# Weighting the experts' products in PE's turn, by a diagonal matrix, instead of on DVE

## What was changed

DVE now multiplies silu and upward part alone, two blocks in one instruction. ACT makes four diagonal matrices per expert, one for each block of tokens, by copying the identity with a scale per partition (the token's share); they stand in `spread`, which has two buffers. PE turns `hb` by a float32 matmul against the diagonal matrix where it had a transpose against the identity. ACT's new step stands behind the silu of the expert's second half, and a new semaphore goes from it to PE.

```diff
--- before.py
+++ after.py
@@ -394,6 +394,7 @@
         wtok = sb("wtok", [P, NB, EXPERTS])
         wsec = sb("wsec", [P, NB, EXPERTS])
         sg = sb("sg", [P, NB, C])
+        spread = [sb(f"spread{n}", [P, NB, P]) for n in range(2)]
         hb = [sb(f"hb{n}", [P, NB, C]) for n in range(2)]
         hT = sb("hT", [P, T])
 
@@ -501,6 +502,7 @@
         weights_ready = sig("weights_ready", 1)
         gu_psum = sig("gu_psum", 2 * EXPERTS)
         silu_done = sig("silu_done", 2 * EXPERTS)
+        share_spread = sig("share_spread", EXPERTS)
         h_ready = sig("h_ready", 2 * EXPERTS)
         hT_psum = sig("hT_psum", EXPERTS)
         hT_ready = sig("hT_ready", EXPERTS)
@@ -778,8 +780,10 @@
                 pe.wait_ge(h_ready, at(h_ready, b, 2 * e + 2))
                 if e:
                     pe.wait_ge(hT_ready, at(hT_ready, b, e))
-                transposes([o_ps[:, blk(t)] for t in range(NB)], [hb[e % 2][:, t, :] for t in range(NB)],
-                           cf("ident32"), hT_psum)
+                pe.wait_ge(share_spread, at(share_spread, b, e + 1))
+                for t in range(NB):
+                    last = nc.tensor.matmul(o_ps[:, blk(t)], hb[e % 2][:, t, :], spread[e % 2][:, t, :], start=True, stop=True)
+                last.then_inc(hT_psum, 1)
 
             def expert_out(b, previous, e):
                 pe.wait_ge(hT_ready, at(hT_ready, b, e + 1))
@@ -1339,10 +1343,10 @@
                 dve.wait_ge(silu_done, at(silu_done, b, 2 * e + half + 1))
                 if e >= 2:
                     dve.wait_ge(hT_psum, at(hT_psum, b, e - 1))
-                for t in (2 * half, 2 * half + 1):
-                    last = nc.vector.scalar_tensor_tensor(hb[e % 2][:, t, :], sg[:, t, :], wtok[:, t, e:e + 1],
-                                                          gu_bank(e)[:, 256 * t + C:256 * t + 256], ALU.mult, ALU.mult)
-                last.then_inc(h_ready, 1)
+                two = slice(2 * half, 2 * half + 2)
+                nc.vector.tensor_tensor(hb[e % 2][:, two, :], sg[:, two, :],
+                                        gu_bank(e)[:, :].rearrange("p (t w) -> p t w", t=NB)[:, two, C:2 * C],
+                                        ALU.mult).then_inc(h_ready, 1)
 
             def maxima0(b, first, n):
                 qb, heads = MAX_TILES0[n]
@@ -1622,6 +1626,15 @@
                 nc.scalar.activation(sg[:, two, :], gu_bank(e)[:, :].rearrange("p (t w) -> p t w", t=NB)[:, two, 0:C],
                                      ACT.Silu).then_inc(silu_done, 1)
 
+            def spread_share(b, e):
+                if e == 0:
+                    act.wait_ge(weights_ready, at(weights_ready, b, 1))
+                else:
+                    act.wait_ge(hT_psum, at(hT_psum, b, e - 1))
+                for t in range(NB):
+                    last = nc.scalar.activation(spread[e % 2][:, t, :], cf("ident32"), ACT.Copy, scale=wtok[:, t, e:e + 1])
+                last.then_inc(share_spread, 1)
+
             def expert_copy(b, e):
                 act.wait_ge(hT_psum, at(hT_psum, b, e + 1))
                 if e:
@@ -1706,6 +1719,8 @@
                         values_in0(b)
                     elif name in ("expert_in0", "expert_inn"):
                         expert_silu(b, *k)
+                        if k[1]:
+                            spread_share(b, k[0])
                     elif name == "expert_turn0":
                         expert_copy(b, k)
                     elif name == "turn_maxima0":
@@ -1772,6 +1787,7 @@
             values_in0(0)
             expert_silu(0, 0, 0)
             expert_silu(0, 0, 1)
+            spread_share(0, 0)
             turn(0, None, 1)
             act.wait_ge(weights_loaded, 16 * N_WEIGHTS)
             by_feature(1, wqk1[:, :])
```

## The computation

```python
router_logits = x_flat @ router_w + router_b
topk_weights, topk_indices = jax.lax.top_k(router_logits, k=2)
topk_weights = softmax(topk_weights)
...
activated = silu(sorted_tokens @ we_gate[e]) * (sorted_tokens @ we_up[e])
ff_out = (activated @ we_down[e]) * sorted_weights[:, None]
output_flat = zeros_like(x_flat).at[sorted_token_idx].add(ff_out)
```

## The kernel as it stood

| | PE | DVE | ACT | POOL |
|---|---|---|---|---|
| busy in the whole span, us | 535.4 (83%) | 454.1 (70%) | 272.2 (42%) | 117.7 (18%) |
| busy from 255 to 266 us, of 11 us | 9.14 | 6.86 | 4.91 | 2.24 |
| busy from 266 to 277 us, of 11 us | 10.87 | 9.91 | 4.24 | 0.00 |
| busy from 277 to 288 us, of 11 us | 10.62 | 8.56 | 5.37 | 0.00 |
| share of the chain that ended last | 49% | 28% | 8% | 1% |

### Profiler output for the unedited kernel

How to read it: one execution, slowest core, us unless ns; L and a number is a source line. 1 busy time by engine, 2 the same in 40 slices (tenths; PEclk the granted TensorE clock), 3 DMA queues, 4 the chain that set the end, 5 groups by cost and what they waited for, 6 DMA issues and landing times.

```text
span 646.1 us, 11602 instructions
## 1 busy us (share of the span) xinstructions
PE 535.4 (83%) x4469; PEld 357.5 (55%) x4469; DVE 454.1 (70%) x1148; ACT 272.2 (42%) x508; POOL 117.7 (18%) x214
## 2 busy tenths in 40 slices
PE   4896797898789899897888898997898895667686
PEld 3685334776556346775556346784565253445454
DVE  3698594689876785689777795788856556687531
ACT  4321484441243586440333785441343781402232
POOL 2610162100200163000200262000200561000200
PEclk9999598999999899999999999999999797867768
DMA  6510103033000104033000103040000000230000
GB/s 190 146 43 18 52 2 97 2 93 99 3 4 2 52 2 116 1 108 85 3 4 1 53 2 114 26 124 29 1 4 3 2 3 16 64 111 3 0 4 16
DMA packets 19830, 27.31 MB, mean 42 GB/s; under 512 B 3008, under 2 KB 18880, under 8 KB 19008
## 3 DMA queue, kind: packets, MB, share of 16 engines
q1 hardware_dynamic: 17664, 25.54, 13.6%
q10 hardware_dynamic: 2112, 1.05, 0.6%
HBM read 18.25 MB, written 7.93 MB: 41 GB/s over the span
## 4 chain that ended last, share of the span: by engine, by line
PE 49%; DVE 28%; ACT 8%; issue 8%; DMA 4%; POOL 1%; SPq 1%; ACTq 0%; DVEq 0%; POOLq 0%
PE gu_ps L773 5%; DVE negm L1430 5%; PE o_ps L858 4%; DVE negm L1353 4%; PE scores L841 4%; PE scores L991 3%; PE y_ps L792 3%; PE scores L974 2%; PE gu_ps L700 2%; PE scores L819 2%; PE scores L979 2%; PE o_ps L1020 2%; DMA qs<-negT 2%; ACT probs L1674 2%; PE scores L995 2%
## 5 line engine op out<-in xcount | busy, mean ns | idle before, releaser
L1818 POOL TENSOR_SCALAR_AFFINE_SELECT probs<-probs 128x128 f32<-128x128 f32 (+2 forms) x176 | 69.2, 399 | 134.2 <-ACT probs L1637 128.9
L1637 ACT ACTIVATE probs<-scores 128x512 f32<-128x512 f32 (+1 forms) x176 | 84.5, 574 | 17.0 <-PE scores L841 16.9
L1674 ACT ACTIVATE probs<-scores 128x1024 f32<-128x1024 f32 x44 | 44.6, 1024 | 78.8 <-PE scores L995 69.6
L1353 DVE TENSOR_REDUCE negm<-scores 128x1 f32<-128x512 f32 (+3 forms) x113 | 69.8, 664 | 9.3 <-PE scores L821 8.6
L1430 DVE TENSOR_REDUCE negm<-scores 128x4 f32<-128x768 f32 (+1 forms) x56 | 54.2, 991 | 16.8 <-PE scores L979 15.9
L773 PE MATMUL gu_ps<-wgu,xnT 128*128 128x256 f32 x224 | 58.7, 388 | 1.2 <-issue 1.2
L1845 POOL TENSOR_TENSOR probs<-probs,const 128x1024 f32<-128x1024 f32 x8 | 18.9, 2385 | 219.6 <-ACT probs L1674 219.6
L841 PE MATMUL scores<-qs,ks 99*128 99x512 bf16 (+3 forms) x256 | 50.8, 328 | 8.6 <-DVE kparts L1278 4.7
L858 PE MATMUL o_ps<-probs,vaug 128*16 128x128 f32 (+3 forms) x512 | 48.3, 474 | 1.7 <-ACT oraw L1593 1.5
L1622 ACT ACTIVATE sg<-gu_ps 128x256 f32<-128x256 f32 x56 | 21.5, 384 | 66.4 <-PE gu_ps L773 63.5
L974 PE MATMUL scores<-mask_qk,constb 128*128 128x384 bf16 (+1 forms) x112 | 43.2, 386 | 3.7 <-DVE negm L1430 3.5
(11 more groups left out here) (226 smaller groups left out, 1064.4 us busy)
## 6 DMA issues: line engine op xcount, KB each, us to landing
dq<-qparts SPq DMA_DIRECT2D x8, 384.0 KB, 2.5
qs<-dq SPq DMA_DIRECT2D x8, 384.0 KB
dk<-kparts SPq DMA_DIRECT2D x4, 528.0 KB, 2.9
ks<-dk SPq DMA_DIRECT2D x4, 528.0 KB
qs<-dq SPq DMA_DIRECT2D x8, 256.0 KB
dk<-kparts SPq DMA_DIRECT2D x4, 384.0 KB, 2.5
ks<-dk SPq DMA_DIRECT2D x4, 384.0 KB
ks<-dk SPq DMA_DIRECT2D x4, 352.0 KB
```

The lines of the kernel that those rows point to most:

```text
L1353: nc.vector.tensor_reduce(negm[0][:, qb, heads[0]:heads[0] + k], src, AX.X, ALU.max, negate=True).then_inc(max_done[0], 1)
L1637: nc.scalar.activation(half_probs(n)[:, 0:w], score_banks[n % 4][:, 0:w], ACT.Exp, scale=SCALE).then_inc(exp_done[0], 1)
L1674: nc.scalar.activation(probs[n % RING][:, :], scores[SCORE_TILES1.index(("exp1", n)) % 2][:, :], ACT.Exp, scale=SCALE).then_inc(exp_done[1 ...
L1818: nc.gpsimd.affine_select(diagonal, diagonal, [[0, len(heads)], [1, P]], ALU.is_ge, 0.0, base=0, channel_multiplier=-1).then_inc(later_zer ...
```

## Measured

Slower: a run takes 2.5% more time than it did.

The changed kernel takes 661.32 us (median of 4 runs, 660.05 to 665.19) against 645.59 us before: 1.0249 times the time, with a 95% interval of 1.0204 to 1.0294. The profiled execution took 661.81 us, with a span of 660.1 us at a mean granted clock of 0.916.

What follows compares the result with a forecast made beforehand. The prediction took PE to bound the experts' stretches: 9.5 us of PE's 14.4 us extra, less some 3 us from DVE's shorter products, with ACT's copies hidden, gave 6.5 us more, from 647.6 to 654 us, range 645 to 664 us.

Steps and rivals of the forecast that it cites:

- A product costs PE 0.45 us more per turn than transposes: Experts' turn of hb on PE: four float32 products 0.89 us against four transposes 0.44 us; over 32 turns 14.4 us more.
- Two thirds of PE's 14.4 us reach the end, 9.5 us: Experts' stretches: of PE's 14.4 us extra for 32 turns, two thirds, 9.5 us, was taken to lengthen the run.
- DVE's shorter product pays some 3 us: Experts' multiplication on DVE: one 256-column instruction saves 0.18 us 64 times, 11.5 us, mostly beside PE; some 3 us shows.
- the rival: Experts' stretches: DVE, not PE, paces; PE's extra time hides, half of DVE's 11.5 us shows, 642 us; no separate chance given.
- ACT's four copies are hidden, with a few tenths lost now and then: After each expert's second silu: at most 1.3 us of copies fit where ACT idled 1.46 us in a middle expert.
- The sum and the chances: Whole kernel: 6.5 us slower, 647.6 to 654 us; chances 0.06 faster by over 2%, 0.70 within, 0.24 slower by over 2%.

## Review

### Why the forecast of 654 us was in its range and still too low

**The main cause, in short.** The change costs 15.7 us (645.6 to 661.3 us). In the profiles (one execution of each kernel) it lies in the experts' stretches, one for each batch, from the layer-norm statistics ahead of them to the addition of the experts' sum; they grew by 16.7 us in all. The largest part is PE's second instruction: with the product against the diagonal matrix in place of the transposes, each expert's turn takes 0.89 us of PE instead of 0.44 us, on the engine that paces the experts. This adds 11.6 to 11.8 us to the four stretches beside DVE's shorter product, and 9.3 us alone. ACT's copies add 8.3 to 8.5 us; beside the product 6.9 of the 8.3 us lie in the first two batches. DVE's shorter product gives back 0.9 us beside the product on PE and 3.4 us beside transposes. Put in one after the other, DVE's part, then PE's, then ACT's, they are -3.4 + 11.8 + 8.3 = 16.7 us. Some 2.6 us of ACT's part are a fall of TensorE's clock in the first batch that did not come in every execution: that stretch took 60.1 us in the changed kernel and 57.5 us in one whose first batch is the same program.

- **A product costs PE 0.45 us more per turn than transposes: right.** The chain after shows 0.89 to 1.01 us for a turn, 0.44 us before. As the Trainium skill says (FP8 and Floating Point Precision, TensorE Precision Notes), true float32 takes four passes through the array; an estimate from that, four times 128 columns at 2.4 GHz, is 213 ns a block, and the trace agrees with 0.89 / 4 = 0.22 us.
- **Two thirds of PE's 14.4 us reach the end, 9.5 us: right for the part alone, low in the change.** No row gave the two thirds; with the product alone the stretches grew by 9.3 us (the kernel took 652.6 us), and that this is so near is in part luck. Put on top of the other two parts the same edit added 11.6 us.
- **DVE's shorter product pays some 3 us: right alone, too much beside the product.** The instruction took 418 ns (forecast 430). With transposes kept, the four stretches fell by 3.4 us and the median (643.2 us) could not be told from before. So the rival, that DVE paces the experts and half of its 11.5 us shows, does not hold. With the product in place it saved 0.9 us. In the changed kernel the chain through the third batch's experts ran on PE alone for 28 us; that the slower PE hides what DVE saves fits this and was not tried by itself.
- **ACT's four copies are hidden, with a few tenths lost now and then: this step failed.** It was argued from a middle expert, where ACT had idled 1.46 us. The copies took what was forecast (390 ns each, 1.26 us for four), and in the third and fourth batch the step nearly held: 0.7 us a batch, most of it at the last expert, where the chain ran through the copies. But with the product and the 256-column multiplication in place and ACT's copies added, the first batch's stretch grew by 3.55 us and the second's by 3.33 us. At the start of the experts ACT has no idle time that is free: in the first batch PE waited 3.4 us for the first matrices, and the copy of the turned block stood behind the second set; in the second batch the copies stood ahead of a copy of weights that PE was waiting for, so that PE idled 2.34 us instead of 1.18 us. About a microsecond after these waits TensorE's granted clock fell to near half for some us (0.51 from 24 to 30 us, 0.52 from 122 to 124 us), and PE's work took longer: eight products in the second batch 2.62 us instead of 1.96 us. With the four copies of the second batch's first expert moved behind the weights' copy, PE waited 1.18 us, the clock stayed at 1.00 and that stretch fell from 47.5 to 45.4 us.
- **The sum and the chances.** The loss was forecast at 6.5 us and measured at 15.7 us; the time lay in the stated range because this reached 10 us above the forecast. 0.70 went to a change within 2%, and the measured 2.5% lies outside it; 0.24 had gone to slower by more than 2%. With ACT's 8.3 us in the sum the same terms give 662 us. That this is near 661.3 us is partly luck: PE's and DVE's terms together were 1.9 us too low (6.5 us, and 8.4 us in the stretches with these two parts alone), and the 647.6 us from which the sum started lay 2.0 us above the median that the kernel before had in the end.

The Trainium skill (ScalarE: Activation LUTs, What ACT_TABLE_LOAD costs) gives an instruction on ACT 186 ns, 93 ns more for a scale read from a pointer, and 0.833 ns per element, with 93 ns of overlap between two in a row. Estimated from it, a copy of 128 elements takes 386 ns and four take 1.26 us; the trace agrees, with 390 ns and 1.26 us.

Left open: in the first batch the fall of the clock came in the profiled executions where PE had idled 3.3 to 3.4 us before its first turn (the change, and the same with transposes), and not where it had idled some 2.7 us or less. In the second batch it came after an idle time of 2.34 us, so the length of this one wait does not settle it. That PE reached the first batch's wait earlier or later came from how fast its products before it had run in that execution (the eight products ahead took 1.89 us in some kernels' profiles and 2.85 to 3.21 us in others, the kernel before among these), and what decides that was not tried.

### What to carry to other kernels

A multiplication that rides on a transpose isn't free: in float32 the product costs PE twice the transposes that it replaces, and where PE paces the stretch, most of that reaches the end (9.3 to 11.8 of 14.4 us here), while the work taken from a neighbour that PE seldom waits for returns little (0.9 to 3.4 of 11.5 us). Room on an engine has to be looked for at the start and the end of a stretch too, not only in a middle repetition: a copy that is hidden in the steady state can stand ahead of the one thing that the pacing engine waits for at the start, or be the last thing that it waits for at the end. And a new idle time of TensorE is to be priced with the slower clock that may follow it.

### What the runs showed of the hardware that was not expected

One more microsecond of idle time on TensorE cost more than a microsecond. With four of ACT's copies ahead of a copy that PE needs instead of behind it, PE's wait in the second batch was 1.16 us longer (2.34 instead of 1.18 us), the stretch 2.07 us (47.47 instead of 45.40 us): the wait ended at 120.90 us, the granted clock was still 1.00 up to 122 us, and 0.52 and 0.63 in the two windows of 2 us from there on, which is the lower level, 1.2 GHz, for most of them. With the shorter wait the clock stayed at 1.00. The Trainium skill (TensorE: Matmul & The Clock Gate, Part 1: The HAM clock gate) describes the two levels and a fall to the lower one after idle time; the trace agrees, with products of 2.62 us that take 1.96 us when the wait is short.
